# Where the keys of three cross attentions are spread to the heads' rows

**Trace summary.** How to read it: one execution, slowest core, us unless ns; L and a number is a source line. 1 busy time by engine, 2 the same in 40 slices (tenths; PEclk the granted TensorE clock), 3 DMA queues, 4 the chain that set the end, 5 groups by cost and what they waited for, 6 DMA issues and landing times. The chain is left out here.

```text
span 7584.9 us, 186897 instructions
## 1 busy us (share of the span) xinstructions
PE 5988.1 (79%) x77007; PEld 4076.0 (54%) x77007; DVE 5292.3 (70%) x10243; ACT 3437.2 (45%) x5918; POOL 2991.3 (39%) x2146
## 2 busy tenths in 40 slices
PE   4665799799889979988997997892989986767775
PEld 1222566466556646655664665682876654545553
DVE  5888788588678858867885887557542238787874
ACT  3554455355445535544553554331333334444442
POOL 5766344244334424433442443221220026666660
PEclk7555999899999989999998999895889987777777
DMA  1000222122122212212221221000000000000000
GB/s 39 2 2 1 60 54 55 47 54 54 45 56 54 54 47 54 54 47 54 54 54 47 55 54 49 8 0 22 0 0 0 0 0 1 0 0 0 0 0 11
DMA packets 205830, 225.19 MB, mean 30 GB/s; under 512 B 94574, under 2 KB 113220, under 8 KB 205380
## 3 DMA queue, kind: packets, MB, share of 16 engines
q1 hardware_dynamic: 205636, 222.45, 11.3%
HBM read 28.79 MB, written 2.10 MB: 4 GB/s over the span
## 5 line engine op out<-in xcount | busy, mean ns | idle before, releaser
L1182 POOL TENSOR_TENSOR p_sq<-p_qn,p_tabB 128x512 f32<-128x512 f32 x768 | 1357.1, 1788 | 1993.3 <-DVE p_qn L894 1993.3
L705 PE MATMUL ps<-p_wqkv,p_zT 128*128 128x512 f32 x1536 | 777.0, 630 | 2.6 <-ACT p_zT L1054 2.6
L872 DVE TENSOR_REDUCE p_ss<-p_sq 128x16 f32<-128x1024 f32 x384 | 468.4, 1220 | 392.1 <-ACT p_sq L1070 392.1
L1070 ACT ACTIVATE p_sq<-ps 128x1024 f32<-128x1024 f32 x384 | 393.4, 1025 | 640.5 <-PE ps L705 640.5
L1341 PE MATMUL ps<-p_prod,k_ident 128*128 128x308 f32 x1280 | 453.4, 513 | 211.4 <-POOL p_prod L1921 211.2
L770 PE MATMUL ps<-p_wo,p_oT 128*128 128x128 f32 x3072 | 398.4, 284 | 147.2 <-ACT p_oT L1097 147.2
L894 DVE TENSOR_TENSOR p_qn<-ps,p_rn 128x1024 f32<-128x1024 f32 x384 | 470.1, 1224 | 13.2
L487 POOL TENSOR_TENSOR p_ring<-p_featT,p_proj 128x308 f32<-128x308 f32 x512 | 449.1, 910 | 73.5 <-ACT p_proj L443 28.6
L1341 PEld LDWEIGHTS ps<-p_prod,k_ident 128*128 128x128 f32 x1280 | 286.8, 232 | 350.5 <-POOL p_prod L1921 239.7
L900 DVE TENSOR_TENSOR p_rope<-p_qn,p_tabA 128x1024 f32<-128x1024 f32 x384 | 474.3, 1235 | 0.4
L907 DVE TENSOR_TENSOR p_rope<-p_rope,p_sq 128x1024 f32<-128x1024 f32 x384 | 466.8, 1216 | 3.6 <-POOL p_sq L1182 3.2
(11 more groups left out here) (359 smaller groups left out, 13176.1 us busy)
## 6 DMA issues: line engine op xcount, KB each, us to landing
p_vwin<-p_vx SPq DMA_DIRECT2D x1152, 130.0 KB, 2.4
p_vwin<-p_vx SPq DMA_DIRECT2D x384, 65.0 KB, 2.0
p_wqkv<-in_L_ffn_Wqkv_dram SPq DMA_DIRECT2D x18, 512.0 KB
p_fz<-k_z SPq DMA_DIRECT2D x48, 128.0 KB
p_fz<-k_z SPq DMA_DIRECT2D x48, 127.0 KB
p_wo<-in_L_ffn_Wo_dram SPq DMA_DIRECT2D x6, 512.0 KB
k_moe_w<-in_L_ffn_W_dram SPq DMA_DIRECT2D x1, 2048.0 KB
out_dram<-k_x SPq DMA_DIRECT2D x1, 2048.0 KB
```

The source lines that it names most:

```text
L705: last = nc.tensor.matmul(ps[:, 2 * l + j, :], zT[p][:, :], wqkv[:, j, h, :], start=True, stop=True)
L872: nc.vector.tensor_reduce(ss[l][:, :], sq[l][:, :, :], AX.X, ALU.add).then_inc(norm[l], 1)
L1182: last = nc.gpsimd.tensor_tensor(out[:, :, :, half * H2:(half + 1) * H2], qn[l][:, :, :, (1 - half) * H2:(2 - half) * H2], bc(tabB[:, :, h ...
```

**Old kernel.**

| what | value |
|---|---|
| median of 3 runs | 7587.86 us (7582.55 to 7590.18) |
| profiled execution | 7586.58 us, span 7584.9 us |
| TensorE (PE) matmul busy | 5988.1 us, 79% |
| VectorE (DVE) busy | 5292.3 us, 70% |
| ScalarE (ACT) busy | 3437.2 us, 45% |
| GpSimd (POOL) busy | 2991.3 us, 39% |
| mean granted TensorE clock | 0.871 |
| product that writes kbd, GpSimd | 96 of 2266 ns (median) |
| scaled keys kT, VectorE | 96 of 287 ns (median) |

**Task.**

```python
def _L1_xattn_ref(Q, K, V, Wq, bq, Wk, bk, Wv, bv, We, be):
    q = (Q @ Wq + bq).reshape(B, L, H, E)          # H = 16 heads, E = 8
    k = (K @ Wk + bk).reshape(B, S, H, E)          # S = 77 keys
    v = (V @ Wv + bv).reshape(B, S, H, E)
    scale = 1.0 / np.sqrt(E)
    scores = jnp.einsum('blhe,bshe->bhls', q, k)
    A = jax.nn.softmax(scale * scores, axis=-1)
    out = jnp.einsum('bhls,bshd->blhd', A, v).reshape(B, L, H * E)
    return out @ We + be
...
x = x + _L1_xattn_ref(_layernorm(x, axis=-1), ctx_1024, ctx_1024, L1_xattn_Wq, L1_xattn_bq, L1_xattn_Wk, L1_xattn_bk, L1_xattn_Wv, L1_xattn_bv, L1_xattn_We, L1_xattn_be)
```

**Patch.** VectorE no longer writes `kT`. After the queries, one scalar_tensor_tensor reads the projected keys from PSUM 16 times over, adds the bias and multiplies with a copy of the mask that holds the scale already, and writes `kbd`. GpSimd's product is gone. The copy of the mask is made once for each phase. In the sampled phase the matmul of the offsets, which overwrites the bank, waits for `kbd` in place of `kT`. The memory of `kT` goes.

```diff
--- before.py
+++ after.py
@@ -1245,20 +1245,19 @@
     scale = float(XD) ** -0.5 * (0.5 if kind == "sampled" else 1.0)
     with ExitStack() as ctx:
         m = Buffers(nc, ctx, w["phase"])
-        passed = m.sem("passed")
+        passed, mask_scaled = m.sem("passed"), m.sem("mask_scaled")
         stat, mv, ve, rstd = m.lanes("stat", [128, 6]), m.lanes("mv", [128, 2]), m.lanes("ve", [128, 1]), m.lanes("rstd", [128, 1])
         xn, xnT, ctxT = m.lanes("xn", [128, 128]), m.lanes("xnT", [128, 128]), m.lanes("ctxT", [128, S2])
-        qT, kT = m.lanes("qT", [128, 128]), m.lanes("kT", [128, S2])
+        qT, scaled_mask = m.lanes("qT", [128, 128]), m.sb("scaled_mask", [128, XH])
         vx = m.lanes("vx", [S2, XH, XD + 1])
         kbd = m.lanes("kbd", [128, XH, S2])
         probs, pT = m.lanes("probs", [128, HG, S2]), m.lanes("pT", [S2, HG, 128])
         nm, rd = m.lanes("nm", [128, HG]), m.lanes("rd", [128, HG])
         o, oT, yb = m.lanes("o", [128, XH, XD]), m.lanes("oT", [128, 128]), m.lanes("yb", [128, 128])
         (stats, moments, var_eps, rstd_ready, xn_ready, xT_ps, xT_ready, qkv_ps, q_ready, kbd_ready, v_ready, s_ps,
-         p_ready, pT_ps, pT_ready, pv_ps, o_ready, oT_ps, oT_ready, y_ps, yb_ready, x_done,
-         k_ready) = (
+         p_ready, pT_ps, pT_ready, pv_ps, o_ready, oT_ps, oT_ready, y_ps, yb_ready, x_done) = (
             m.sems(n) for n in ("stats", "moments", "var_eps", "rstd", "xn", "xT_ps", "xT", "qkv_ps", "q", "kbd", "v", "s_ps",
-                                "p", "pT_ps", "pT", "pv_ps", "o", "oT_ps", "oT", "y_ps", "yb", "x_done", "k"))
+                                "p", "pT_ps", "pT", "pv_ps", "o", "oT_ps", "oT", "y_ps", "yb", "x_done"))
         sampled = kind == "sampled"
         if not sampled:
             max_ready, sub_ready, rd_ready = m.sems("max"), m.sems("sub"), m.sems("rd")
@@ -1315,7 +1314,7 @@
 
                 def offsets(l, n):
                     pe.wait_ge(q_ready[l], n[1])
-                    pe.wait_ge(k_ready[l], n[1])
+                    pe.wait_ge(kbd_ready[l], n[1])
                     nc.tensor.matmul(ps[:, 2 * l, 0:XH * NK], qT[l][:, :], k["T_Woff"][:, :], start=True, stop=True
                                      ).then_inc(off_ps[l], 1)
 
@@ -1471,8 +1470,11 @@
 
             @block.vector
             def _(dve):
+                nc.vector.tensor_scalar(scaled_mask[:, :], k["headmask"][:, :], scale, None, ALU.mult).then_inc(mask_scaled, 1)
                 for l in range(LANES):
                     nc.vector.memset(vx[l][:, :, XD:XD + 1], 1.0).then_inc(x_done[l], 1)
+                dve.wait_ge(mask_scaled, 1)
+                dve.sem_inc(passed, 1)
 
                 def statistics(l, n):
                     nc.vector.bn_stats(stat[l][:, :], cols(k["x"], n[0] * LANES + l)).then_inc(stats[l], 1)
@@ -1489,9 +1491,9 @@
 
                 def add_biases(l, n):
                     dve.wait_ge(qkv_ps[l], n[1])
-                    nc.vector.tensor_scalar(kT[l][:, :], ps[:, 2 * l, 128:128 + S2], w["bk"][:, 0:1], scale, ALU.add, ALU.mult
-                                            ).then_inc(k_ready[l], 1)
                     nc.vector.tensor_scalar(qT[l][:, :], ps[:, 2 * l, 0:128], w["bq"][:, 0:1], None, ALU.add).then_inc(q_ready[l], 1)
+                    nc.vector.scalar_tensor_tensor(out=kbd[l][:, :, :], in0=bc(ps[:, 2 * l, 128:128 + S2], 1, XH), scalar=w["bk"][:, 0:1],
+                                                   in1=bc(scaled_mask[:, :], 2, S2), op0=ALU.add, op1=ALU.mult).then_inc(kbd_ready[l], 1)
                     nc.vector.tensor_tensor(vx[l][:, :, 0:XD], ps[0:S2, 2 * l + 1, 0:128].rearrange("p (h d) -> p h d", d=XD),
                                             w["bv"][0:S2, :].rearrange("p (h d) -> p h d", d=XD), ALU.add).then_inc(v_ready[l], 1)
 
@@ -1901,12 +1903,6 @@
                     pool.wait_ge(var_eps[l], n[1])
                     nc.gpsimd.tensor_tensor(rstd[l][:, :], ve[l][:, :], k["minus_half"][:, 0:1], ALU.pow).then_inc(rstd_ready[l], 1)
 
-                def spread_keys(l, n):
-
-                    pool.wait_ge(k_ready[l], n[1])
-                    nc.gpsimd.tensor_tensor(kbd[l][:, :, :], bc(kT[l][:, :], 1, XH), bc(k["headmask"][:, :], 2, S2), ALU.mult
-                                            ).then_inc(kbd_ready[l], 1)
-
                 def distances(l, c, n):
                     if c < 2:
                         pool.wait_ge(chain[l], n[0] * 11 + 11)
@@ -1937,8 +1933,6 @@
                         if R:
                             distances(r1, 3, rn)
                         if F:
-                            spread_keys(f1, fn)
-                            spread_keys(f0, fn)
                             distances(f0, 0, fn)
                             distances(f1, 0, fn)
                         if R:
```

**After the run.** The kernel now needs 0.78% more time.

The changed kernel takes 7645.92 us (median of 4 runs, 7643.08 to 7649.21) against 7587.14 us (7582.55 to 7590.18) of the kernel before: 58.8 us more, a ratio of 1.0078 with a 95% interval of 1.0061 to 1.0096. It is slower.

What follows compares the result with a forecast made beforehand. Dense slots were taken as paced by a ring of waits including VectorE's fixed order, the sampled attention as limited by VectorE. 7587 + 29 (dense) + 4 (sampled) = 7620 us, range 7600 to 7643 us.

Steps and rivals of the forecast that it cites:

- The cost of the new instruction: VectorE's write of the scaled, masked keys: forecast 1.50 us, where the scaled keys that go took 0.30 us.
- hold back r1's subtraction by 1.2 us: Dense slots: longer VectorE work ahead of r1's softmax subtraction makes it come 1.2 us later.
- f0's scores would follow: Dense slots: f0's scores, which come after r1's transposes on TensorE, also move 1.2 us later.
- f1's scores would win back 0.3 us: Dense slots: f1's scores no longer wait for GpSimd's product and regain about 0.3 us.
- these 29 us: Dense phases: 0.9 us more a slot, in 32 dense slots 29 us slower.
- no engine is full in the dense phases: Dense attentions: no engine is the limit; a ring of waits including VectorE's fixed order paces a slot.
- The sampled phase as nearly even: Sampled attention, 16 slots: 2.3 us a slot back against 2.4 us added, some 4 us slower with mask and offsets.
- The waiting VectorE operation: Sampled attention: a 128x80 operation held until GpSimd's products end; without them about 2.3 us a slot come back.
- The strongest way to the other side: Dense slots: VectorE's idle time absorbs the instruction, TensorE regains 45.1 us, near 7543 us; faster by over 0.2%: chance 0.07.

**Why the prediction was wrong.**

The main cause of the measured 59 us has two parts of about equal size. VectorE's longer write of the keys stands ahead of the other pair's softmax subtraction and makes each of the 32 dense slots 0.94 us longer, read between slots at the full clock. And TensorE runs at its low clock for more of the time: its mean in the dense phases fell from 0.90 to 0.82. The dense phases lost 2.04 us a slot, so that 1.1 us a slot are left for the clock. With filler matmuls in both kernels, which brought both to a clock of about 0.86, they differed by 0.91 us a slot and 28.4 us in all, and the other half of the loss was not there. At the low clock eight records of score matmuls take 4.45 us where they take 2.32 us at the full clock.

An estimate from the clocks gives the second part too. The clock has two levels, so that a slot of 21.52 us at a mean of 0.84 spends 2 x 0.16 x 21.52 = 6.9 us at 1.2 GHz. The kernel before has such slots, and they take 2.07 us more than its slots of 19.45 us at 1.00, 0.3 us for each microsecond at the low clock. By the same working the mean slot spends 4.1 us there before and 8.0 us after, which makes about 1.2 us a slot.

Step by step, with f0 and f1 for the two lanes whose keys are written and r1 for the lane of the other pair whose softmax subtraction stands between them on VectorE:

- The cost of the new instruction was forecast as 1.50 us from a row of 512 elements out of PSUM. It took 1.487 us. Right.
- That it would hold back r1's subtraction by 1.2 us and that f0's scores would follow: right. The subtraction came 1.88 us after VectorE took up f0's results, before it was 0.67 us, and f0's scores came 1.19 us later. With f0's keys alone given back to GpSimd the kernel took 7601.2 us, with f1's alone 7648.8 us (7582.5 us for the kernel before on that chip): the instruction costs most of its price where it stands ahead of that subtraction. With the subtraction moved ahead and nothing else changed it took 7607.0 us.
- That f1's scores would win back 0.3 us, since GpSimd no longer holds them, which leaves 0.9 us a slot and 29 us in all for VectorE's delay: right in the sum, 0.94 us at the full clock. The way there was a little different: f1's scores won back 0.67 us, and part of it was lost again behind them.
- That these 29 us were the whole loss of the dense phases: this is the step that failed. The measured loss there was 61 us in 30 slots. The forecast took TensorE's durations from rows at the full clock (four score records in 1.20 us), though the slot that they open takes 21.52 us at a granted clock of 0.84, and the one ahead of it 19.48 us at 1.00. It also said that no engine is full in the dense phases; TensorE is busy for 17.6 us of the slots of 19.45 us, but for 20.7 us of those of 21.52 us, so its slower matmuls show in the time. It had no term for the clock and gave no reason for that. The missing term was 1.1 us a slot, as large as the one that was there, and so the forecast of 7620 us stands against 7645.9 us measured.
- The sampled phase as nearly even, 4 us slower: it was 3.8 us faster over 15 slots, a small miss. The waiting VectorE operation did come free as forecast; its 32 instances went from a median of 1342 ns to 319 ns.
- The strongest way to the other side, 45 us of TensorE's waits for kbd won back: the waits did go, 18.5 us of them in the dense phases, and there they only made VectorE's 1.19 us into 0.94 us.

The clock's swing inside the kernel before, and then inside the changed kernel, slot by slot:

```profile
4993.62:5013.10 19.48, 17.66 (x135) 15.75 (x134) 11.27 (x33) 7.88 (x15) 5.97 (x6) 1.00 0.00 0
5013.10:5034.62 21.52, 20.72 (x135) 17.79 (x135) 11.31 (x34) 7.88 (x15) 5.97 (x6) 0.84 0.00 0
5034.62:5054.07 19.45, 17.62 (x135) 15.75 (x135) 11.27 (x33) 7.88 (x15) 5.97 (x6) 1.00 0.00 0
```

```profile
5030.41:5054.08 23.67, 22.29 (x134) 18.79 (x133) 13.63 (x33) 7.88 (x15) 1.49 (x4) 0.78 0.00 0
5054.08:5075.24 21.16, 19.50 (x134) 16.50 (x133) 13.49 (x32) 7.87 (x15) 1.49 (x4) 0.92 0.00 0
```

In the kernel before, slots at the full clock mostly take turns with slots that hold a stretch at 1.2 GHz. In the changed kernel no slot is at 1.00, and these two are at 0.78 and 0.92. What TensorE did before its clock fell differs. In the changed kernel 28 of the 30 slots have the new wait of 1.07 us for the exponentials, and 20 of them a fall beside it. The kernel before and the kernels in which r1's subtraction is not held up have none there as long as they have no fillers, nor has the changed kernel with three matmuls in that wait. But eight slots of the changed kernel have the wait and no fall beside it. And in the kernel before the clock falls late in the slot, with no wait for 8 us ahead of it:

```profile
5024.00:5026.00 2.00, 2.00 (x20) 2.00 (x19) 0.83 (x4) 0.00 (x0) 0.00 (x0) 1.00 0.00 0
5026.00:5028.00 2.00, 2.00 (x10) 1.82 (x10) 0.50 (x3) 0.00 (x0) 0.00 (x0) 0.54 0.00 0
```

The Trainium skill, TensorE: Matmul & The Clock Gate, section on the clock gate, says that a monitor of how busy TensorE has been lately sets one of two rates, 1.2 or 2.4 GHz. The trace agrees on the two rates (0.50 and 1.00 in stretches of 1 us). That the new wait brings falls fits it; the fall after 8 us without a wait shows that waits are not all of it.

What stays open: why a slot falls in one pattern or another. Without the new wait the clock did not come back to 0.90: it was 0.84 with f0's keys on GpSimd and 0.85 with the subtraction first, and five fillers a slot took the kernel before from 0.90 to 0.86. Therefore it is shown that half of the loss is absent at equal clock and that the early falls belong to the new wait; why the clock stays lower without it is not known.

**What to carry to other kernels.**

Before moving work to an engine with idle time, look at what stands behind it in that engine's fixed order. The 1.2 us ahead of another pair's subtraction cost nearly 1 us a slot at the full clock. With one of the two writes left on VectorE, the kernel was 66 us slower, clock included, where that write stood ahead of the subtraction, and 18.7 us slower where it stood behind it. Take durations of TensorE from several slots and read the granted clock beside them. Where a kernel swings between the two clock levels, a change of a microsecond in the length of a slot can cost or give back as much again through the clock, so the range should be widened for it. Here the clock added 1.1 us a slot to a direct cost of 0.94 us.

**What the runs showed of the hardware.**

- Filler matmuls in TensorE's waits, which cost nothing at the full clock (a slot of 19.44 us as without them), made the kernel before 39 us slower (7625.0 against 7585.9 us), with a mean clock in the dense phases of 0.86 in place of 0.90. The sign was not expected: more matmuls, and less of the time at the high rate. The Trainium skill, TensorE: Matmul & The Clock Gate, section on the clock gate, also says that the point of the change shifts from run to run; the three or more executions of each kernel here stayed within 20 us of one another, so the sign is not chance, and its reason was not found.
- TensorE's clock fell to 1.2 GHz in slots of the dense phases (all but the first of a phase) in which TensorE never waited longer than 1.6 us: in the kernel before mostly every other slot, with the last wait, one of 0.51 us, 8 us before the fall. A new wait of 1.07 us in 28 slots brought falls beside it in 20 of them; where the wait was gone or filled by three large matmuls there were none, and 4 in 30 slots where four small matmuls filled it.
- A small VectorE operation that reads and writes SBUF alone stood still while GpSimd worked on SBUF. In a slot of the kernel before two of them took 2.82 us. The same two in a slot of the changed kernel's sampled phase:

```profile
7061.27 0.55 DVE L1512 TENSOR_SCALAR p_loc<-p_loc,k_pos,p_sgn_l 128x80 f32<-128x80 f32 x2
```

They took 2.82 us beside GpSimd's product and 0.55 us without it, while VectorE's reads from PSUM beside the same product kept their 0.3 us. The Trainium skill, VectorE: DVE Perf Modes, says in its section on two Vector instructions with no wait between them that an instruction in a two-port mode reads through a second SBUF interface that it shares with GpSimd. The trace fits this, though it does not show in which mode an instruction ran.
